# A four-layer conditional chain: sample rows of x by one gather, expert rows gathered in two halves, token centring as a matrix product

### What does this kernel compute?

```python
# layer 0: two Gram-Schmidt bases (128x32), a gated low-rank response
x = x + strength * (((x @ basis) @ basis.T[:, :R]) @ resp_w.T + resp_b + safety_bias)
# layer 1: layer norm, normalization over a sample's 32 tokens, style, top 2 of 8 experts
h = (x - mu) * rsqrt(var + 1e-05) * ln_g + ln_b
m_t = h.mean(1, keepdims=True)
v_t = h.var(1, keepdims=True)
h_norm = (h - m_t) * rsqrt(v_t + 1e-08)
h = h_norm * gamma[:, None, :] + beta[:, None, :]
gates, idx = top_k(softmax(h_flat @ router_w), 2)      # gates then divided by their sum
hid = relu(einsum('nd,edf->nef', h_flat, exp_w1) + exp_b1)
y = einsum('ned,ne->nd', einsum('nef,efd->ned', hid, exp_w2) + exp_b2, combine)
x = x + y
# layer 2: each sample has one of 8 experts (128 -> 512 -> 128, gelu), residual, layer norm
# layer 3: a rotation of each four values by the sample's theta and phi
```

### What does the change do?

x: one indirect gather reads whole samples (64 rows of 4,096 values, one per partition), the queue of SyncE writes them to DRAM in four parts and reads them back as tiles. Expert rows: the two slots of each token are ordered, the lower and the higher, and gathered apart; the lower slot never belongs to the last expert, so ten lower gathers wait only for the blocks of the first seven experts. A higher gather waits for all blocks and, from the fifth on, for a transpose four tiles back; the six lower ones left go between them. expert_rows is zeroed first. Token centring: `cent` is the identity less the mean over a sample's 32 rows; `cent` times h0 gives the centred rows, h0 transposed times `cent` the centred and transposed ones, and a product of their squares with `mean4` the variance, all in PSUM; ln_g and ln_b enter the scale and the shift.

```diff
-                sp.wait_ge(x_ready[r], 16 * (TILES // RING))
+            sp.wait_ge(xs_ready, 16)
+            rows = NS // GROUPS
+            for g in range(GROUPS):
+                sp.dma_start(xdram[g * GW:(g + 1) * GW, :].rearrange("(s t) d -> s (t d)", t=T),
+                             xs[g * rows:(g + 1) * rows, :]).then_inc(xs_stored[g], 16)
+            for g in range(GROUPS):
+                sp.wait_ge(xs_stored[g], 16)
+                sp.dma_start(g128(X, g), xdram[g * GW:(g + 1) * GW, :].rearrange("(i p) d -> p i d", p=P)).then_inc(x_ready[g], 16)
+            for g in range(GROUPS):
+                sp.wait_ge(x_ready[g], 16)
...
+            for b in range(0, NB1, RING):
+                n = min(RING, NB1 - b)
+                sp.dma_start(edram[b * P:(b + n) * P, :].rearrange("(r p) d -> p r d", p=P), es[:, 0:n, :]).then_inc(rows_zero, 16)
             for j in range(NB2):
                 norm_rows(j)
+            sp.wait_ge(rows_zero, 16 * ((NB1 + RING - 1) // RING))
...
+            def row_done(b):
+
+                sp.wait_ge(es_stored[b % RING], 16 * (b // RING + 1))
+                sp.sem_inc(rows_done, 1)
...
-            def gather_x(i):
-                if i >= RING:
-                    pool.wait_ge(x_ready[i % RING], 16 * (i // RING))
-                pool.indirect_dma_start(
-                    out=X[:, i, :], out_offset=None, in_=x.rearrange("s t d -> (s t) d"),
-                    in_offset=bass.IndirectOffsetOnAxis(ap=mapx[:, i:i + 1], axis=0)).then_inc(x_ready[i % RING], 16)
-
             pool.wait_ge(mapx_ready, 1)
-            for i in range(RING):
-                gather_x(i)
+            pool.indirect_dma_start(
+                out=xs, out_offset=None, in_=x.rearrange("s t d -> s (t d)"),
+                in_offset=bass.IndirectOffsetOnAxis(ap=order[:, 0:1], axis=0)).then_inc(xs_ready, 16)
...
-            def centre(g):
-                h, ss = over_tokens(g)
-                pool.wait_ge(tmean_ready, g // 2 + 1)
-                pool.tensor_tensor(h, h, spread(tmean, ss), ALU.subtract).then_inc(centred_even, 1)
...
                 pool.wait_ge(h_scaled, g + 1)
-                pool.tensor_tensor(h, h, spread(betaT, ss), ALU.add).then_inc(h_ready, 1)
-
+                link(pool.tensor_tensor(betaS[:, ss], trr[:, ss], gammaT[:, ss], ALU.mult))
+                link(pool.tensor_scalar(betaS[:, ss], betaS[:, ss], lres[:], None, ALU.mult))
+                link(pool.tensor_tensor(betaS[:, ss], betaS[:, ss], betaT[:, ss], ALU.add))
+                pool.tensor_tensor(h, h, spread(betaS, ss), ALU.add).then_inc(h_ready, 1)
...
-                pool.wait_ge(es_stored[r], 16 * len(range(r, NB1, RING)))
-
-            def gather_y(i):
+            def gather_y(i, k):
+                done = (ylo_ready, yhi_ready)[k][i % RING]
                 if i >= RING:
-                    pool.wait_ge(yg_ready[i % RING], 32 * (i // RING))
-                for k in range(2):
-                    pool.indirect_dma_start(
-                        out=yg[:, i, k, :], out_offset=None, in_=edram,
-                        in_offset=bass.IndirectOffsetOnAxis(ap=sloti[:, i, k:k + 1], axis=0)).then_inc(yg_ready[i % RING], 16)
+                    pool.wait_ge(done, 16 * (i // RING))
+                pool.indirect_dma_start(
+                    out=yg[:, i, k, :], out_offset=None, in_=edram,
+                    in_offset=bass.IndirectOffsetOnAxis(ap=lohi[:, k, i:i + 1], axis=0)).then_inc(done, 16)
...
+            pool.wait_ge(lohi_ready, 1)
+            lower = pool.value_load(cb6[0:1, 0:1], min_val=1, max_val=NB1)
+            pool.wait_ge(rows_done, lower)
+            pool.sem_inc(lower_done, 1)
+            pool.wait_ge(lower_done, 1)
+            for i in range(EARLY):
+                gather_y(i, 0)
+            pool.wait_ge(rows_done, NB1)
             for i in range(TILES):
-                gather_y(i)
+                if i >= RING:
+                    pool.wait_ge(xT2_ps, i - RING + 1)
+                gather_y(i, 1)
+                if i % 2 == 1 and EARLY + i // 2 < TILES:
+                    gather_y(EARLY + i // 2, 0)
...
             def square(g):
-                cols = slice(g * GW, (g + 1) * GW)
-                act.wait_ge(centred_odd if g % 2 else centred_even, g // 2 + 1)
-                act.activation(sq[:, cols], hT[:, cols], ACT.Square).then_inc(sq_ready, 1)
+                act.wait_ge(c_ps, g + 1)
+                act.activation(sq[:, g * GT:(g + 1) * GT, :], ps[C_BANK[g]][:].rearrange("p (i d) -> p i d", d=D),
+                               ACT.Square).then_inc(sq_ready, 1)
...
-            def gain(g):
-                act.wait_ge(h0T_ps, g + 1)
-                act.activation(hT[:, g * GW:(g + 1) * GW], ps[H0T_BANK[g % 2]][:], ACT.Identity,
-                               bias=col[:, c_lnb:c_lnb + 1], scale=col[:, c_lng:c_lng + 1]).then_inc(hT_raw, 1)
...
+            def variance(g):
+                pe.wait_ge(sq_ready, g + 1)
+                for j in range(GT):
+                    last = mm(ps[C_BANK[g]][:, j * SPT:(j + 1) * SPT], sq[:, g * GT + j, :], mean4[:], start=True, stop=True)
+                last.then_inc(tvar_ps, 1)
+
             for g in range(GROUPS):
                 pe.wait_ge(h0A_ready, g + 1)
                 pe.wait_ge(h0B_ready, g + 1)
-                if g >= 2:
-                    pe.wait_ge(hT_raw, g - 1)
                 for j in range(GT):
-                    last = pe.transpose(ps[H0T_BANK[g % 2]][:, j * P:(j + 1) * P], h0[:, g * GT + j, :], ident[:])
-                last.then_inc(h0T_ps, 1)
-
-            pe.wait_ge(tstd_ready, 1)
-            busy(LOGIT_BUSY, 6)
+                    last = mm(ps[C_BANK[g]][:, j * D:(j + 1) * D], cent[:], h0[:, g * GT + j, :], start=True, stop=True)
+                last.then_inc(c_ps, 1)
+                for j in range(GT):
+                    last = mm(ps[CT_BANK[g]][:, j * P:(j + 1) * P], h0[:, g * GT + j, :], cent[:], start=True, stop=True)
+                last.then_inc(ct_ps, 1)
+                if g:
+                    variance(g - 1)
+            variance(GROUPS - 1)
...
+            def variance_of(g):
+                ss = slice(g * SPG, (g + 1) * SPG)
+                dve.wait_ge(tvar_ps, g + 1)
+                dve.tensor_scalar(tve[:, ss], ps[C_BANK[g]][:, 0:SPG], lng2[:], EPS_T, ALU.mult, ALU.add).then_inc(tvar_ready, 1)
+
+            def scale_of(g):
+                h, ss = over_tokens(g)
+                dve.wait_ge(tstd_ready, g + 1)
+                link(dve.reciprocal(trr[:, ss], trs[:, ss]))
+                if g == GROUPS - 1:
+                    dve.tensor_tensor(betaS[:, ss], trr[:, ss], gammaT[:, ss], ALU.mult)
+                link(dve.tensor_tensor(tsc[:, ss], trr[:, ss], gammaG[:, ss], ALU.mult))
+                dve.wait_ge(ct_ps, g + 1)
+                dve.tensor_tensor(h, ps[CT_BANK[g]][:].rearrange("p (s t) -> p s t", t=T), spread(tsc, ss),
+                                  ALU.mult).then_inc(h_scaled, 1)
...
-                dve.wait_ge(hT_raw, g + 1)
-                link(dve.tensor_reduce(tsum[:, ss], h, AX.X, ALU.add))
-                if g % 2 == 0:
-                    dve.tensor_scalar_mul(tmean[:, ss], tsum[:, ss], 1.0 / T).then_inc(tmean_ready, 1)
-                else:
-                    dve.scalar_tensor_tensor(h, spread(tsum, ss), -1.0 / T, h, ALU.mult, ALU.add).then_inc(centred_odd, 1)
-            for g in range(GROUPS):
-                h, ss = over_tokens(g)
-                dve.wait_ge(sq_ready, g + 1)
-                link(dve.tensor_reduce(tvar[:, ss], sq[:, g * GW:(g + 1) * GW].rearrange("p (s t) -> p s t", t=T),
-                                       AX.X, ALU.add))
-                dve.tensor_scalar(tve[:, ss], tvar[:, ss], 1.0 / T, EPS_T, ALU.mult, ALU.add).then_inc(tvar_ready, 1)
-            for g in range(GROUPS):
-                h, ss = over_tokens(g)
-                dve.wait_ge(tstd_ready, g + 1)
-                link(dve.reciprocal(trr[:, ss], trs[:, ss]))
-                link(dve.tensor_tensor(tsc[:, ss], trr[:, ss], gammaT[:, ss], ALU.mult))
-                dve.tensor_tensor(h, h, spread(tsc, ss), ALU.mult).then_inc(h_scaled, 1)
+                variance_of(g)
+                if g:
+                    scale_of(g - 1)
+            scale_of(GROUPS - 1)
+            h, ss = over_tokens(GROUPS - 1)
+            link(dve.scalar_tensor_tensor(betaS[:, ss], betaS[:, ss], lres[:], betaT[:, ss], ALU.mult, ALU.add))
             dve.wait_ge(h_scaled, GROUPS)
-            dve.tensor_tensor(h, h, spread(betaT, ss), ALU.add).then_inc(last_ready, 1)
+            dve.tensor_tensor(h, h, spread(betaS, ss), ALU.add).then_inc(last_ready, 1)
...
+            f0, f1 = slotf[:, :, 0], slotf[:, :, 1]
+            dve.tensor_copy(cb6[:], cb[0:1, E - 2:E - 1])
+            dve.tensor_tensor(lohf[:, 0, :], f0, f1, ALU.min)
+            dve.tensor_tensor(lohf[:, 1, :], f0, f1, ALU.max)
+            dve.tensor_tensor(isl[:, 0, :], f0, f1, ALU.is_lt)
```

(116 more changed lines are left out.)

10 lines of the change are left out of this document (4 added, 6 removed).

### What did one profiled run look like?

The page is one execution under the profiler, slowest core; times in us unless marked ns, Lnnn a source line. Parts: engine busy times, 40 slices in busy tenths (PEclk is TensorE's granted clock), DMA queues, the critical chain, the costliest instruction groups (busy, mean ns, idle before and its releaser), DMA issues.

```text
span 283.2 us, 6376 instructions
## 1 busy us (share of the span) xinstructions
PE 212.6 (75%) x1442; PEld 174.1 (61%) x1442; DVE 175.2 (62%) x677; ACT 129.0 (46%) x390; POOL 131.8 (47%) x202
## 2 busy tenths in 40 slices
PE   3758999753487247999999999997889877799100
PEld 2135665452256244799999999983578666699100
DVE  4868865488995994365556555540255777678720
ACT  2323453625614142366667666640457554567000
POOL 4577774014240264755544554205778874101270
PEclk9975555586575555999999999999999999999855
DMA  0212179953343510244656564544345555340010
GB/s 16 40 40 56 50 196 346 308 121 72 83 81 80 165 37 1 58 107 100 108 113 102 107 102 111 92 132 118 88 132 160 132 135 145 94 129 21 24 40 0
DMA packets 34023, 28.62 MB, mean 101 GB/s; under 512 B 7122, under 2 KB 26620, under 8 KB 33988
## 3 DMA queue, kind: packets, MB, share of 16 engines
q1 hardware_dynamic: 28420, 17.53, 25.3%
q0 software_dynamic: 2976, 5.97, 9.6%
q10 hardware_dynamic: 2592, 4.72, 5.7%
HBM read 23.54 MB, written 5.05 MB: 101 GB/s over the span
## 4 chain that ended last, share of the span: by engine, by line
PE 50%; DVE 22%; POOL 11%; issue 7%; DMA 3%; ACT 3%; SPq 1%; POOLq 0%; DVEq 0%; ACTq 0%
PE bank L1011 17%; PE bank L1031 12%; POOL big L601 6%; PE bank L1078 4%; PE bank L912 3%; POOL ohp L569 2%; DVE panels L1170 2%; PE bank L830 2%; PE bank L1007 2%; DVE x1r L1261 2%; PE bank L868 1%; DMA big<-expert_rows,sloti 1%; DVE bst L1266 1%; DVE big L1454 1%; PE bank L961 1%
## 5 line engine op out<-in xcount | busy, mean ns | idle before, releaser
L588 POOL DMA_INDIRECT hg<-h_rows,map x39 | 36.9, 947 | 34.3 <-PE bank L1007 28.6
L1031 PE MATMUL bank<-w,hid 128*128 x312 | 41.4, 276 | 0.0
L1011 PE MATMUL bank<-hgT,ws 128*128 128x128 f32 x312 | 41.3, 276 | 0.0
L601 POOL DMA_INDIRECT big<-expert_rows,sloti x32 | 30.8, 962 | 22.5 <-DMA expert_rows<-es 13.6
L1031 PEld LDWEIGHTS bank<-w,hid 128*128 128x128 f32 x312 | 38.0, 192 | 0.3 <-issue 0.2
L750 ACT ACTIVATE hid<-bank,bh 128x128 f32<-128x128 f32 x78 | 24.4, 363 | 30.2 <-PE bank L1011 30.2
L1011 PEld LDWEIGHTS bank<-hgT,ws 128*128 128x128 f32 x312 | 37.9, 192 | 0.0
L1390 DVE TENSOR_SCALAR hid<-bank,bh 128x128 f32<-128x128 f32 x78 | 23.8, 346 | 20.2 <-PE bank L1011 20.2
L799 ACT ACTIVATE hid<-bank,bh 128x128 f32<-128x128 f32 x88 | 25.1, 368 | 16.9 <-PE bank L1011 16.9
L868 PE MATMUL bank<-ones 128*128 128x512 bf16 x80 | 27.2, 477 | 4.8 <-ACT trs L631 3.5
L1011 PE MATMUL bank<-big,ws 128*128 x176 | 25.4, 288 | 4.7 <-ACT big L787 3.7
(11 more groups left out here) (323 smaller groups left out, 379.5 us busy)
## 6 DMA issues: line engine op xcount, KB each, us to landing
ws<-in_L_cond_Wi_dram ACTq DMA_DIRECT2D x18, 256.0 KB, 2.7
b2blk<-in_L_cond_exp_b_dram SPq DMA_DIRECT2D x39, 64.0 KB, 3.3
expert_rows<-es SPq DMA_DIRECT2D x39, 64.0 KB, 2.8
w<-in_L_cond_exp_w_dram SPq DMA_DIRECT2D x1, 2048.0 KB, 15.1
gb<-in_L_cond_gamma_dram SPq DMA_DIRECT2D x22, 64.0 KB, 2.7
gb<-in_L_cond_beta_dram SPq DMA_DIRECT2D x22, 64.0 KB, 3.0
h_rows<-big SPq DMA_DIRECT2D x4, 256.0 KB, 3.3
ws<-in_L_cond_Wi_dram SPq DMA_DIRECT2D x4, 256.0 KB, 2.6
```

What stands on the lines that cost most here:

```text
L588: pool.indirect_dma_start(out=hg[:, b % RING, :], out_offset=None, in_=hdram, in_offset=bass.IndirectOffsetOnAxis(ap=map1[:, b:b + 1], axi ...
L601: pool.indirect_dma_start(out=yg[:, i, k, :], out_offset=None, in_=edram, in_offset=bass.IndirectOffsetOnAxis(ap=sloti[:, i, k:k + 1], axi ...
L1011: last = mm(ps[2 + 2 * (c // 2) + u][:, c % 2 * P:(c % 2 + 1) * P], ws[:, w, c * P:(c + 1) * P], rows, start=True, stop=True)
L1031: last = mm(ps[6 + u][:, 0:D], hid[:, u, c, :], w2[:, bass.ds(e, 1), c, :], start=(c == 0), stop=(c == FC - 1))
```

### What were the times without the change?

| what | before |
|---|---|
| median of 3 runs | 289.01 us |
| profiled execution | 284.92 us, span 283.2 us |
| busy: PE, DVE, ACT, POOL | 75%, 62%, 46%, 47% |
| mean granted TensorE clock | 0.821 |
| gathers of x (L482) | 16, issued from 10.8 to 32.5 us, 2.5 us to landing |
| transposes of x on TensorE (L830) | from 18.5 to 37.2 us |
| last gather for the expert blocks (L588) | issued at 178.4 us |
| gathers of expert rows (L601) | 32, 962 ns each |

### Did it help?

Change in run time: +3.8%.

The changed kernel took 297.93 us (median of 10 runs, 295.3 to 302.99) against 286.44 us for the kernel before (10 runs): a ratio of 1.038 [1.033, 1.043], 3.8% slower. The ratio leaves out executions more than 1.5% over the fastest of their kernel, one before and three after; the medians, over all ten, would give 1.040. The profiled execution took 300.49 us, 2.6 us over its median, where that of before took 284.92, 1.5 us under its own; the traces therefore lie some 4 us further apart (298.7 less 283.2, 15.5 us) than the medians (11.5 us). Durations of stages are compared from the traces, totals from the medians.

A forecast was written before the change was run, and what follows sets the result against it. The prediction took GpSimd's queue, issuing 32 row gathers one every 1.25 us, to set the last stage's pace. From 289 us it took 10 for early gathers and 4 for centring, added 1 for x: about 276 us, range 270 to 282.

The forecast's parts named there:

- The sum: Whole kernel: 289 less 10 for gathers, less 4 for centring, plus 1 for x, about 276 us.
- 10 us earlier: Last stage: ten gathers moved ahead of the last expert's blocks let the blocks end at 253 us, not 263.1.
- the other side: Slower by over 1%, chance 0.02: early gathers start about 188 us, cost 8; late x costs some 6; about 290 us.
- 29 us with 172 matmuls: Last stage before the change: the stretch with gathers awaited; the next 19 us hold 154 matmuls, about 2.2 us a block.
- 3 to 4 us for VectorE: Last stage: VectorE, near 2.7 us a block with gaps, gives back this much over eight or nine blocks.
- nothing or 1 us: New path of x, beside the orthogonalization: worth nothing, or costs 1 us where TensorE waits for the first group.
- 4 us less: Token centring, 12.8 us of mostly serial VectorE passes: sum, centring and squares' reduction leave VectorE, saving about 4 us.

### Why was the prediction wrong?

The prediction was 276 us with a range of 270 to 282, faster with 0.94; the changed kernel took 297.9 against 286.4. Main cause: on SyncE's queue the change puts a wait for the landing of each expert block's store. Taking only these waits away brought 297.9 us to 288.8, 9.1 of the 11.5 us between the two kernels. The sum began at 289.0 us, the median of three runs; over ten the kernel before took 286.4.

- **SyncE's waits, missing from the sum.** The sum gave the early gathers no price on SyncE's queue, which now counts the finished stores for them. SyncE issues a block's store, waits for the one before to land (2.9 us median from its issue), and then issues a later block's bias load and the next store, some 1.2 us with the register loads. Two stores share such a cycle of 3.9 to 4.1 us (the chain of waits has stores issued at 127.40, 131.30 and 135.35 us), 2.0 to 2.1 us a block where TensorE needs 1.9. With four buffers for es and four for the biases VectorE soon waits for SyncE: 79.0 us from the first sum to the last, 71.1 without the waits. The stores lag as well, so the store that frees the early gathers is issued at 193.2 us although its rows were ready at 190.2. The Trainium skill (DMA: Bandwidth & Descriptors, section "Anatomy of one DMA — SWDGE (gpsimd) path") says that a semaphore wait happens on the issuing sequencer before dispatch. The trace agrees: SyncE's own queue waited 27 times for these landings, 16.5 us in all, with bias loads and stores behind it. The same section puts the fixed cost of a DMA that GpSimd issues near 2.0 us; these 64 KB stores, issued by SyncE, took 2.7 to 3.4 us from issue to landing.

- **Ten gathers in otherwise idle time, "10 us earlier".** The prediction had ten gathers fill the time from GpSimd's last block gather, 179 us, to 192, and gain 10 us. The early gathers wait for something later: the stores of the first 33 of 39 blocks, which all experts but the last fill with these inputs. Six blocks of 1.9 us cannot hide ten gathers of 1.25 us, and GpSimd works in order. In the changed kernel the first higher gather issued at 209.7 us, behind all ten. Without SyncE's waits they still began only 10 us before the last store landed and took 13. With the waits and the new path of x both taken out, layer 2's first product came 13.6 us after the last sum into es, where the kernel before has 10.6 and the kernel with the centring alone 10.7; the blocks from there took 60.7 us, against 61.7 and 63.4. So the runs show no gain of the split, in place of 10 us. The prediction named this release and this order of GpSimd for the other side, within a chance of 0.02.

- **The pace of layer 2.** The prediction read 29 us with 172 matmuls, before the change, as a wait for gathers. But the chain of waits of the kernel before passes through no gather after 218.7 us; it loops through VectorE's scaling, rotation and combination, the transpose and the products, 6.7 us for two blocks. In the run without SyncE's waits, with the gathers ten ahead, the loop takes the same 6.7 us, and the 16 combinations 44.0 us where they took 45.3 before. The predicted 3 to 4 us for VectorE was the right suspect, mis-sized: it had 2.7 us a block, the loop takes 3.35. Three to four loops of 6.7 against 4.5 us (two blocks back to back) are 7 to 9 us, which no earlier gather gives back.

- **x, predicted as nothing or 1 us.** One gather of 64 rows of 16 KB took 8.6 us to land, SyncE's queue then 4.3 us to issue the four stores, and the first load 4.8 us to land: the first tile reached TensorE at 28.6 us instead of 18.5. TensorE then waited 6.5 us inside the orthogonalization, which needs it at every panel, and the crowded transposes cost 2 more. Layer 0 began 8.0 us late. The path of x alone made the kernel 5.1 us slower (292.4 against 287.3); undone beside SyncE's waits it gave 4.5 us. Undone with the waits left in, it gave only 2.3, in part because ten zeroing writes and 44 loads then hold up the stores of h (31.1 us from the last router product to the first up product, 28.6 in the changed kernel).

- **Centring, predicted as 4 us less.** The size was right: with the centring alone the kernel took 282.9 us, 3.8 less, and the stretch from layer 0's first sum to the last router product went from 29.8 to 25.9 us. Serial passes left VectorE for an engine with idle time. But in these traces only some 2.3 us lie before GpSimd's last shift; 1.7 us lie in the router products behind it, which took 3.9 us at half the clock (0.50) before and 2.1 us at full clock (1.00) with the centring alone. The prediction didn't have that part, so its 4 us were in part luck.

- **TensorE's clock, a small term not foreseen.** In the changed kernel TensorE idled 5.3 us before the first transpose of layer 2, and the granted clock fell. Windows of the changed kernel, the idle stretch and the one after:

```profile
207.50:213.30 5.80, 0.55 (x3) 0.06 (x1) 0.35 (x1) 0.00 (x0) 4.41 (x5) 0.87 0.47 147
213.30:218.80 5.50, 5.47 (x15) 2.25 (x16) 2.13 (x6) 0.28 (x1) 3.77 (x4) 0.52 0.19 48
```

  The twelve filler products ahead of the first block then took 5.0 us near half clock, 1.2 GHz, instead of 2.8 before the change, where the clock was 1.00, and these 2.3 us are on the chain. Without SyncE's waits, after 3.4 us of idleness, they took 4.2 us, so 0.8 of the 9.1 us that the waits cost is this; with x as before as well, after 3.2 us, they took 4.4. So 1.7 of the 3 us that the split put ahead of layer 2's first product is this term.

As a ladder from the kernel before: the centring -3.8 us, the zeroing and the split gathers +1.4 (282.9 to 284.3, within the noise), the new path of x +4.5, SyncE's waits +9.1. That is +11.2 against the measured +11.5, but each step is the difference of neighbouring runs, so that the sum closes proves nothing. Other pairs of runs price the same steps otherwise: x at 5.1 us when added alone to the kernel before and at 2.3 when undone with SyncE's waits left in, and SyncE's waits at 11.4 when taken away with x as before (295.6 to 284.3). So the parts don't simply add, but the waits are the largest either way.

### What carries over to other kernels?

Before work is moved earlier, find the event that releases it, not the moment at which its engine is idle, and lay the count of items times their price against what is left after that event. A wait added to a DMA queue costs everything issued behind it: put the landing time and the issues between two waits beside the pace of the stage. And follow the chain of waits through a slow stretch before naming its limit: a busy or late engine that the chain doesn't pass through gives nothing back.

### What did the runs show of the hardware?

- One indirect gather of 64 rows of 16 KB (1 MB) took 8.6 us from issue to landing, some 120 GB/s, while the small loads of weights ran beside it; a gather of 128 rows of 512 B took 2.5 us.
- Writing 1 MB of it to DRAM in four parts took SyncE's queue 4.3 us to issue, and a part, stored or loaded, landed 3.7 to 5.7 us after its issue; the expert blocks' 64 KB stores landed in 2.9 us.
- Without SyncE's waits, with four indirect gathers of 512 B rows issued one behind the other beside the blocks' stores, the first landed in 5.3 us; in the changed kernel no gather of these rows took over 3.9, and the first gather for the blocks, before the change, took 2.4 us.
- From GpSimd's last issue of an output store to the end of the span were 7.6 us in the three traces with one gather for x and 8.8 to 8.9 us in the five with sixteen; the cause isn't shown.
